# Every on-chip tensor begins at a multiple of 64 bytes; the choice's shares move into the room of the best sums

### What does this kernel compute?

```python
x = x + xattn0(layernorm(x), ctx)     # 16 heads of 32
x = x + ffn0(layernorm(x), ...)       # silu(h Wg + bg) * (h Wu + bu) @ Wd + bd, plus experts
x = x + xattn1(layernorm(x), ctx)     # 16 heads of 64, relu, second product, norm
x = x + ffn1(layernorm(x), ...)       # W_exp, butterfly, gelu, butterfly, W_con

# the experts of ffn0, chosen for every token
q = (h @ Wq).reshape(b, t, 2, H, 64);  sim = einsum("btphn,hkpn->pbthk", q, keys)
sx, sy = top_k(sim, 8)                             # 8 of 64 keys, in both halves
scores, pk = top_k(sx[..., :, None] + sy[..., None, :], 8)   # 8 best of the 64 sums
w = silu(h . down_embed[idx]) * softmax(scores);   out = sum(w * up_embed[idx])
```

### Which lines change?

Nearly every allocation goes through a new function, `place`. Where the bytes of a tensor in one partition leave 1 to 32 over a multiple of 64, it allocates another 32 bytes behind the tensor. The instructions and their order are as before but for one operand: the choice writes the shares of the softmax where the eight best sums (`best2`) were, and has no tensor `share`. In ffn0 the choice's own tensors are allocated without `place`. The local name `place` in two functions becomes `unit_at` and `whole`.

```diff
+def place(stack, nc, name, shape, dt=F32):
+
+    t = stack.enter_context(nc.sbuf_tensor(name, shape, dt))
+    if 0 < 4 * math.prod(shape[1:]) % 64 <= 32:
+        stack.enter_context(nc.sbuf_tensor(name + "_rest", [P, 8], F32))
+    return t
...
-              "soft": [RH, TOPK], "norm": [2, RH], "share": [RH, TOPK], "high": [PICKS], "ranks": [TOPK]}
+              "soft": [RH, TOPK], "norm": [2, RH], "high": [PICKS], "ranks": [TOPK]}
...
-    return {name: sb(name, [P] + shape, kinds.get(name, F32)) for name, shape in shapes.items()}
+    room = {name: sb(name, [P] + shape, kinds.get(name, F32)) for name, shape in shapes.items()}
+
+    room["share"] = room["best2"]
+    return room
...
# attention, ffn0 and ffn1 alike
-        sb = lambda name, shape, dt=F32: ctx.enter_context(nc.sbuf_tensor(f"{pre}_{name}", shape, dt))
+        sb = lambda name, shape, dt=F32: place(ctx, nc, f"{pre}_{name}", shape, dt)
...
-                wk, wv, wqT = [early.enter_context(nc.sbuf_tensor(f"{pre}_{name}", [P, DC, D], F32)) for name in ("wk", "wv", "wqT")]
+                wk, wv, wqT = [place(early, nc, f"{pre}_{name}", [P, DC, D]) for name in ("wk", "wv", "wqT")]
...
# ffn0
-        room = choice_room(sb)
+        room = choice_room(lambda name, shape, dt: ctx.enter_context(nc.sbuf_tensor(f"{pre}_{name}", shape, dt)))
```

More of the change, by code:

```diff
@@ L14 @@
 from contextlib import ExitStack
+import math
 F32 = mybir.dt.float32
@@ L386, in attention @@
     AT = ROWS_AT[layer]
-    place = lambda u: (u // UNITS, u % UNITS // TILES, u % TILES)
+    unit_at = lambda u: (u // UNITS, u % UNITS // TILES, u % TILES)
     def phase_fills(b, k):
@@ L469, in attention @@
             with ExitStack() as early:
-                sb_early = lambda name, shape: early.enter_context(nc.sbuf_tensor(f"{pre}_{name}", shape, F32))
+                sb_early = lambda name, shape: place(early, nc, f"{pre}_{name}", shape)
                 vm, vr = [sb_early(f"vm{i}", [P, VM])[:, :] for i in range(2)], sb_early("vr", [P, VM])[:, :]
@@ L883, in scores @@
                 def scores(u):
-                    b, g, t = place(u)
+                    b, g, t = unit_at(u)
                     pe.wait_ge(z["q_done"], b * FT + (g + 1) * CG)
@@ L1510, in load_next @@
                     CT = DC * BATCH * CTX
-                    place = y[:, :, :].rearrange("p t d -> p (t d)")
+                    whole = y[:, :, :].rearrange("p t d -> p (t d)")
                     sp.wait_ge(z["xn_ready"], BLOCKS * TILES)
                     for c in range(DC):
-                        sp.dma_start(place[:, 0:CT].rearrange("p (c b s) -> p c b s", c=DC, b=BATCH)[:, c, :, :],
+                        sp.dma_start(whole[:, 0:CT].rearrange("p (c b s) -> p c b s", c=DC, b=BATCH)[:, c, :, :],
                                      a["ctxT"][:, c * P:(c + 1) * P, :].rearrange("b p s -> p b s")).then_inc(s["kv_first"], 16)
-                    sp.dma_start(place[:, CT:CT + DC * BATCH * REM].rearrange("p (c s) -> p c s", c=DC),
+                    sp.dma_start(whole[:, CT:CT + DC * BATCH * REM].rearrange("p (c s) -> p c s", c=DC),
                                  a["ctxR"].rearrange("(c p) s -> p c s", p=P)).then_inc(s["kv_first"], 16)
@@ L2136, in sb @@
     def sb(stack, name, shape, dt=F32):
-        return stack.enter_context(nc.sbuf_tensor(f"both_{name}", shape, dt))
+        return place(stack, nc, f"both_{name}", shape, dt)
     with ExitStack() as third:
```

### What does the profiler show before the change?

One profiled execution on the slowest core, in us unless ns is written; L12 is line 12 of the kernel. 1 busy time (PEld: TensorE's weight loads), 2 busy tenths in 40 slices (PEclk: granted clock), 3 DMA queues, 4 the chain that ended last, 5 costly groups with the idle time before them and its releaser, 6 DMA issues. The chain is left out here.

```text
span 4464.9 us, 59524 instructions
## 1 busy us (share of the span) xinstructions
PE 4282.5 (96%) x21688; PEld 3455.8 (77%) x21688; DVE 2212.9 (50%) x5593; ACT 1536.6 (34%) x3176; POOL 446.5 (10%) x495
## 2 busy tenths in 40 slices
PE   6999998999999999999999999899999998999999
PEld 4767766778888888888888887677777777888887
DVE  3434464787666666666666662334434442222222
ACT  3565554242221212121221211444444442222322
POOL 8888600000000000000000000000000000000000
PEclk7999999999999999999999999899999999999999
DMA  7675735766464646545464665200100015010000
GB/s 194 153 203 133 236 117 212 252 229 237 155 205 152 202 171 197 184 153 208 153 204 145 204 219 167 67 18 29 39 31 29 29 38 189 28 56 28 28 28 38
DMA packets 189068, 598.30 MB, mean 134 GB/s; under 512 B 27912, under 2 KB 40408, under 8 KB 161036
## 3 DMA queue, kind: packets, MB, share of 16 engines
q1 hardware_dynamic: 174860, 544.56, 35.6%
q0 software_dynamic: 13952, 50.34, 5.2%
HBM read 486.76 MB, written 107.10 MB: 133 GB/s over the span
## 5 line engine op out<-in xcount | busy, mean ns | idle before, releaser
L177 PE MATMUL ff_acc<-ff_w_s,ff_hid_s 128*128 128x512 f32 x3072 | 755.8, 395 | 0.0
L177 PEld LDWEIGHTS ff_acc<-ff_w_s,ff_hid_s 128*128 128x128 f32 x3072 | 569.7, 189 | 118.6
L177 PE MATMUL ff_work<-both_xnT,ff_w_s 128*128 128x512 f32 x2304 | 562.8, 397 | 12.3 <-DVE ff_w_s L1797 12.3
L177 PE MATMUL ff_work<-ff_xnT_s,ff_w_s 128*128 128x512 f32 x2304 | 543.4, 389 | 0.5 <-issue 0.5
L177 PEld LDWEIGHTS ff_work<-both_xnT,ff_w_s 128*128 128x128 f32 x2304 | 434.8, 189 | 117.6 <-DVE ff_w_s L1797 12.7
L177 PEld LDWEIGHTS ff_work<-ff_xnT_s,ff_w_s 128*128 128x128 f32 x2304 | 432.4, 188 | 90.9 <-issue 1.3
L1807 DVE TENSOR_TENSOR ff_hid_s<-ff_hid,ff_hid_s 128x512 fp32r<-128x512 f32 x256 | 177.0, 691 | 610.6 <-ACT ff_hid_s L1719 610.3
L177 PE MATMUL ff_acc<-ff_wcon,both_room 128*128 128x512 f32 x1536 | 378.3, 395 | 0.0
L927 PE MATMUL at_mixed<-at_v,at_ptS 128*128 128x66 f32 (+5 forms) x2560 | 329.7, 277 | 21.9 <-ACT at_ptS L1060 21.9
L1742 ACT ACTIVATE ff_silu<-ff_work,ff_bg 128x512 f32<-128x512 f32 x128 | 88.2, 689 | 748.9 <-PE ff_work L177 748.8
L927 PEld LDWEIGHTS at_mixed<-at_v,at_ptS 128*128 128x128 f32 (+1 forms) x2560 | 323.1, 200 | 27.3 <-ACT at_ptS L1060 27.3
(11 more groups left out here) (261 smaller groups left out, 5899.9 us busy)
## 6 DMA issues: line engine op xcount, KB each, us to landing
ff_w_s<-scratch_w1s SPq DMA_DIRECT2D x112, 1024.0 KB, 4.8
ff_w_s<-scratch_w2s SPq DMA_DIRECT2D x224, 512.0 KB, 3.6
ff_w_s<-scratch_w1s SPq DMA_DIRECT2D x112, 512.0 KB, 4.1
at_bw<-in_up_w POOLq DMA_DIRECT2D x44, 512.0 KB, 5.7
at_bw<-in_down_w POOLq DMA_DIRECT2D x44, 512.0 KB, 6.2
scratch_w1s<-ff_w_s SPq DMA_DIRECT2D x16, 1024.0 KB, 4.9
scratch_w2s<-ff_w_s SPq DMA_DIRECT2D x32, 512.0 KB, 5.1
both_xin<-scratch_x SPq DMA_DIRECT2D x9, 1024.0 KB, 4.9
```

What stands on the lines that cost most here:

```text
L177: last = pe.matmul(out, lhsT(x), rhs(y), start=start and k == 0, stop=stop and k == 2)
```

### What were the times without the change?

| | |
|---|---|
| median of 3 runs | 4464.97 us |
| the profiled execution's own time | 4466.64 us |
| its span | 4464.9 us |
| mean granted TensorE clock | 0.979 |
| TensorE matmul busy | 4282.5 us (96%) |
| VectorE busy | 2212.9 us (50%) |
| ScalarE busy | 1536.6 us (34%) |
| GpSimd busy | 446.5 us (10%) |
| queue q1, share of the 16 DMA engines | 35.6% |

### Faster or slower?

Run time stayed within half a per cent, down by 0.21%.

| | before | after |
|---|---|---|
| median | 4466.32 us (20 runs, 4454.11 to 4471.82) | 4458.09 us (20 runs, 4445.73 to 4462.54) |
| ratio | | 0.9979, 95% interval 0.9972 to 0.9986 |
| span of the profiled execution | 4464.9 us | 4457.7 us |
| its mean granted TensorE clock | 0.979 | 0.977 |

What follows compares the result with a forecast made beforehand. The prediction took TensorE to bound the kernel, busy for 4282.5 of 4464.9 us. Its only counted term was 1 us of gain from attention 0's output product: 4465 - 1 = 4464 us, range 4446 to 4474.

Steps and rivals of the forecast that it cites:

- What bounds the kernel: Whole kernel: TensorE bounds it, busy for 4282.5 of 4464.9 us; the change adds and removes no work.
- VectorE and the loads take the same time at an odd multiple of 32 and at a multiple of 64: Line 1206 in attention: 682 ns even, 681 ns odd; 1024 KB loads: 4.8 us odd, 4.9 us even.
- No cost of the odd place: ffn0, two `xnT` against the same weights: even 243 ns per matmul, odd 236 ns, so odd places cost nothing.
- The output product of attention 0 as the one row that could gain: Attention 0, odd stationary `oT_s`: 266 ns per matmul; at 249 ns a gain of 6.5 us, counted as 1 us.
- Shifted tensors that meet other reads more often, 15 us slower: Strongest slower case: 2 ns more on each of ffn0's 7680 large matmuls, 4480 us; chance of slower 0.12.
- The shares in the room of the best sums cost nothing: The choice in ffn0: the same instruction writes elsewhere, off TensorE's path, so no cost.

### Why was the prediction right in its range and wrong in its reason?

The predicted time was 4464 us with a range of 4446 to 4474. Measured was 4458.09 us, 0.9979 of before (0.9972 to 0.9986), within the range. It had counted 1 us of gain, and 8 us came. That the time lies so near the forecast is in part luck: the layout gained 14 us, and a lower granted clock, which the prediction did not have, took 6 us back.

**The main cause.** The change moves large tensors by 32 bytes against the shared ones, and TensorE's pace depends on where the moving and the stationary operand stand relative to each other. In ffn0 the products of the shared `xnT` with the weights went from 562.8 to 555.1 us (2304 matmuls), in ffn1 those of `wcon` with `room` from 378.3 to 375.5 us. A single pad of 32 bytes behind `eps` in ffn0, put into the kernel before, gave 554.6 us for the former and 0.9986 of the time (0.9975 to 0.9998). It is the distance, not the multiple of 64: with everything shifted by another 32 bytes, so that no large tensor begins at a multiple of 64, the kernel still took 4456.1 us, 0.9982 of before. And with the distance in ffn0 put to 64 bytes while every large tensor stayed at a multiple of 64, the products of the shared `xnT` took 562.4 us again.

**What bounds the kernel: right.** TensorE is busy for 96% in both traces, and no instruction was added or removed.

**VectorE and the loads take the same time at an odd multiple of 32 and at a multiple of 64: right.** The VectorE line that writes the tensor which moved takes 681 ns before and after, the 1024 KB load of weights 4.8 us in both.

**"No cost of the odd place": the step that failed.** The prediction compared the shared `xnT`, at a multiple of 64, at 243 ns with the second `xnT`, at an odd multiple of 32, at 236 ns, against the same odd weights, and concluded that place costs nothing. Most of the difference of 7 ns was the cost of placement: the faster pair stood at the same place of 512 bytes, the slower one 160 bytes apart. With both pairs at the same place they ran at 237.8 and 235.8 ns, so 2 ns of it are something else. The row spoke against the one theory that was asked of it, that odd places are slow, and was taken for no effect of placement at all. It left a question open: why do two groups of one shape, one source line and one partner differ by 3% in a stretch without waits? Read as the cost of a distance, it would have named the group in which most of the gain came: 7.7 us. What the other groups gained on top, about 6 us, is about what the lower clock took.

**The output product of attention 0 as the one row that could gain: wrong.** Its `oT_s` went to a multiple of 64, and it took 103.3 us after 102.3. Its busy time says little of placement, as the granted clock is low in this stage (0.93 and 0.92 in its first 800 us): in four kernels in which its two operands stand 384 bytes apart it took 97.7, 100.2, 102.3 and 103.3 us. From start to start, with distances of 400 ns and more left out, it went from 234.9 to 234.1 ns, 0.3 us in all. The 17 ns per matmul over the others, which the prediction priced at 6.5 us, were the clock: before the change 40 of the 384 products start in stretches at a granted clock of 0.5 (1.2 GHz), where the starts are 427 ns apart instead of 235, which is 20 ns on the mean; after it there are 48 such products, and 17 in the kernel shifted by another 32 bytes.

**Shifted tensors that meet other reads more often, 15 us slower: the wrong sign in the sum, but not without ground.** The output product of ffn0 did lose, 755.8 to 759.4 us; from start to start it is 0.5 ns on each of 3072 matmuls, 1.6 us. The other groups gained more.

**The shares in the room of the best sums cost nothing: not tested alone, and nothing speaks against it.** The pace of the matmuls accounts for the gain within 2 us without them, and the single pad of 32 bytes, which leaves the shares in their own room, gave ffn0's part.

**The clock was not in the sum.** At equal granted clock the layout of after is 14 us faster, and the pace of the matmuls gives 15.7 us; the runs of after had a clock of 0.9779 against 0.9798 of before, which is 6 us at 3.1 us for 0.001. The kernel shifted by another 32 bytes had 0.9781, so the lower clock was seen twice with these distances. Whether and why the layout causes it is open: ffn0's dense window has 1.00 in both traces, and attention is where it falls (0.93 in the first 800 us of before, 0.92 of after), but a kernel with a still better layout had 0.9793.

**How far the cause reaches.** With `eps`, `bg` and `bu` allocated behind the large tensors, so that those of ffn0, attention 1 and ffn1 begin at the same place of 512 bytes as the shared ones, the kernel took 4419.9 us, 0.9907 of before (0.9889 to 0.9926), without more memory than the change takes. The change got 8 of these 44 us (at equal clock 14 of 45), as it turned distances of 160, 480 and 32 into 192, 448 and 64, which is better, a little better and no better. The distance of a pair is not the whole account: products whose own pair kept the distance 0 changed too, `fold` with the shared `xnT` in ffn0 from 231.4 ns between starts before to 230.1 after and 226.7 in this kernel. The slow starts lie at the beginning of a chain of such products, so what runs before it seems to matter too; that was not tested alone.

What happens inside TensorE is not shown. The weight loads have the same duration in fast and slow groups (188 and 189 ns), so the traces do not tell which of the two reads waits. The Trainium skill, "SBUF — State Buffer", section "SBUF: two separate sides", has it that within the engine side only the port pair of VectorE and GpSimd causes contention and TensorE never waits on anyone. No run here tests another engine against TensorE; but TensorE's pace did change with the places of its own two operands, by 6.5 ns of 244, so that sentence cannot be taken to mean that placement is free. The Trainium skill, "TensorE: Matmul & The Clock Gate", section "Step-by-step: what each phase is for", gives TensorE two independent read ports, one for the moving operand and one for the weights. By that, the pace should be the same at all distances; here the same products took 237.8 ns at 0 and 244.3 ns at 160, and the measurement decides.

### What carries over to other kernels?

Where TensorE is the bound and runs long chains of large products, compare busy time per matmul across groups of one shape in a stretch at full clock; if they differ without waits, look at the starts of the two operands modulo 512 bytes, and put small tensors behind the large ones so that both begin at the same place. Alignment of each tensor by itself is not the aim. Judge a change of well under 1% with the granted clock of each run beside its time, since here 0.001 of clock was 3.1 us.

### What did the runs show of the hardware that was not expected?

- Pace of a 128x512 product in fp32r halves by (stationary start - moving start) modulo 512, shared `xnT` against ffn0's weights, busy time over count: 237.8 ns at 0, 240.9 at 192, 244.3 at 160, 244.1 at 64. From start to start inside the chains, where the tail of the last matmul of each chain is not in the number, it is less: at 0 the starts are evenly 226.7 ns apart; at 192 they repeat with a period of three, 231.6, 226.0 and 229.2 ns, as many as the split has products.
- The place by itself does nothing here: the second `xnT` and its weights, always at distance 0, stood at 288, 320, 352, 128 and 192 modulo 512 in the six kernels, and their starts were 226.8 or 226.9 ns apart in each.
- Whether the period is 512 bytes or 256 is not shown. At 448 the first product of attention 1 repeats 231, 226 and 229 ns, nearly as the pair at 192 does, and no pair of large products stood at 256. Where a chain at distance 0 had settled, its starts were 227 ns apart in every pair.
- A distance of 0 is not all. `ff_acc` of ffn0 stands at 0 in all six kernels and takes 752.3 to 759.7 us, 245 to 247 ns each; its starts are some 260 ns apart at the beginning of a group of 12 and 227 ns at its end. How soon it gets there differs between the kernels: about 227 ns (median) from the fifth on with the distance in ffn0 at 64, only from the eleventh on in after. The first product of attention 1 fell from 191.6 us to between 189.3 and 190.9 at distance 448 and was hardly better at 0 (189.1). What slows those is open; the slow part lies at the start of a chain, behind other products.
- The mean granted clock differed between kernels that differ almost in placement alone: 0.9779 and 0.9781 in the two with the distances of after, 0.9798 before, 0.9793 both in the fastest kernel (distance 0) and in the one with ffn0 at distance 64. It does not simply follow the pace.
